# Moving the taps of Mamba's B and C in two parts, with a two-pass sum

### What is the reference?

```python
xBC = conv_general_dilated(xBC_ncl, conv_w, padding=[(D_CONV - 1, 0)], feature_group_count=CONV_DIM, ...)   # 4 taps
xBC = silu(xBC + conv_b)
x, Bm, Cm = xBC[..., :half], xBC[..., half:half + 16], xBC[..., half + 16:]
...
x = x + 0.5 * ffn(layernorm(x));  x = x + mamba(layernorm(x));  x = x + 0.5 * ffn(layernorm(x))
```

### What does the change do?

ScalarE now rounds the product to the high part (float32r), VectorE makes the low part as product minus high part, both parts are shifted by four transfers each, and the sum is two float32r matmuls, one for each part, with a float32r copy of `sum_taps` that ScalarE makes once. The two `taps` tiles lie in two buffers of the FFN stages (`h[0]` and `h[1]`). In the loop the low part stands behind the statistics of y on VectorE. `wait_taps` on TensorE, ahead of the next writer of the product's bank, now waits for the low part in place of the copy.

```diff
+        sb("sum_r", [P, (BLOCKS + 1) * STATE], F32R)
...
         act.activation(self.R["after_r"][:, :], self.R["after"], ACT.Copy)
+        act.activation(self.R["sum_r"][:, :], self.R["sum_taps"], ACT.Copy)
...
-    taps, moved = sb("taps", [P, L]), sb("moved", [P, L])
-    (taps_moved,) = sems("taps_moved")
+    taps = [one[:, :].bitcast(F32R) for one in spare]
+    moved = [sb(f"moved_{k}", [P, L], F32R) for k in ("hi", "lo")]
+    high_moved, low_moved, low_made = sems("high_moved low_moved low_made")
...
             for k in range(TAPS):
                 rows = slice(k * 2 * STATE, (k + 1) * 2 * STATE)
-                sp.dma_start(moved[rows, PAD - k:], taps[rows, 0:L - PAD + k]).then_inc(taps_moved, 16)
+                sp.dma_start(moved[0][rows, PAD - k:].bitcast(F32), taps[0][rows, 0:L - PAD + k].bitcast(F32)).then_inc(high_moved, 16)
+            sp.wait_ge(low_made, s + 1)
+            for k in range(TAPS):
+                rows = slice(k * 2 * STATE, (k + 1) * 2 * STATE)
+                sp.dma_start(moved[1][rows, PAD - k:].bitcast(F32), taps[1][rows, 0:L - PAD + k].bitcast(F32)).then_inc(low_moved, 16)
...
-                act.wait_ge(taps_moved, s * TAPS * 16)
-            act.activation(taps[:, :], bank[:, :], ACT.Copy).then_inc(taps_copied, 1)
+                act.wait_ge(high_moved, s * TAPS * 16)
+            act.activation(taps[0], bank[:, :], ACT.Copy).then_inc(taps_copied, 1)
...
+        def taps_low(s, bank=PTAPS):
+
+            now(dve, taps_copied, s)
+            if not isinstance(s, int) or s:
+                dve.wait_ge(low_moved, s * TAPS * 16)
+            dve.tensor_tensor(taps[1], bank[:, :], taps[0], ALU.subtract).then_inc(low_made, 1)
...
             g.own.link(g.square())
             rate()
+            taps_low(0, first_taps)
             for k in range(len(ARTANH) - 1, -1, -1):
...
             y_stats(s - 1, 3)
+            taps_low(s + 1)
             time_lines(g, s, p, True)
...
-            pe.wait_ge(taps_moved, s * TAPS * 16 + TAPS * 16)
-            pe.matmul(PBC[0:NC + STATE, :], R["sum_taps"], moved[:, :], start=True, stop=True).then_inc(bc_ready, 1)
+            pe.wait_ge(high_moved, s * TAPS * 16 + TAPS * 16)
+            pe.matmul(PBC[0:NC + STATE, :], R["sum_r"][:, :], moved[0][:, :], start=True, stop=False)
+            pe.wait_ge(low_moved, s * TAPS * 16 + TAPS * 16)
+            pe.matmul(PBC[0:NC + STATE, :], R["sum_r"][:, :], moved[1][:, :], start=False, stop=True).then_inc(bc_ready, 1)
...
-            now(pe, taps_copied, s)
+            pe.wait_ge(low_made, s + 1)
...
     m.masked_product(0, 1)
+    m.taps_low(1)
     m.z_stats(0)
...
-        mamba = mamba_stage(nc, R, ctx, signals, norms[1], loading)
+        mamba = mamba_stage(nc, R, ctx, signals, norms[1], loading, tiles.h[0:2])
```

More of the change, by code:

```diff
@@ L977, in start, with mamba_stage @@
             engine.sem_inc(one, 1)
-def mamba_stage(nc, R, ctx, signals, norm, loading):
+def mamba_stage(nc, R, ctx, signals, norm, loading, spare):
     X, bk = R["X"], R["bank"]
@@ L1084, in clear @@
                 pool.memset(xl[p][:, 0:PAD].bitcast(F32), 0.0)
-            pool.memset(moved[:, 0:PAD], 0.0)
+            for part in moved:
+                pool.memset(part[:, 0:PAD].bitcast(F32), 0.0)
             pool.memset(carry[:, :, 0:1], 0.0)
@@ L1408, in clear, with first_times @@
             dve.memset(mv2[:, :, 2], EPS)
-        def first_times(g, rate, rate_made):
+        def first_times(g, rate, rate_made, first_taps):
             g.own.link(g.plus_two())
@@ L1552, in vector @@
         o = Ops()
-        (o.clear, o.x_low, o.first_times, o.block_decays, o.states_part, o.y_sum, o.y_stats, o.y_moments, o.y_variance,
+        (o.clear, o.taps_low, o.x_low, o.first_times, o.block_decays, o.states_part, o.y_sum, o.y_stats, o.y_moments, o.y_variance,
          o.z_stats, o.residual, o.xdt_product, o.xdec_product, o.b_of_chunks, o.g_masked, o.scan, o.masked_product,
          o.begin_times, o.first_time_lines, o.step) = (
-             clear, x_low, first_times, block_decays, states_part, y_sum, y_stats, y_moments, y_variance, z_stats, residual,
+             clear, taps_low, x_low, first_times, block_decays, states_part, y_sum, y_stats, y_moments, y_variance, z_stats, residual,
              xdt_product, xdec_product, b_of_chunks, g_masked, scan, masked_product, begin_times, first_time_lines, step)
@@ L2118, in vector_program @@
     weights.vector_out(dve)
-    m.first_times(g, lambda: weights.vector_rate(dve), lambda: dve.wait_ge(weights.rate_ready, 2))
+    m.first_times(g, lambda: weights.vector_rate(dve), lambda: dve.wait_ge(weights.rate_ready, 2), ffn1.PG[0])
     weights.vector_centre(dve)
```

### What does the profiler show before the change?

How to read it: one execution, slowest core, us unless ns; L and a number is a source line. 1 busy time by engine, 2 the same in 40 slices (tenths; PEclk the granted TensorE clock), 3 DMA queues, 4 the chain that set the end, 5 groups by cost and what they waited for, 6 DMA issues and landing times. The chain is left out here.

```text
span 403.4 us, 9161 instructions
## 1 busy us (share of the span) xinstructions
PE 386.3 (96%) x2567; PEld 310.6 (77%) x2567; DVE 329.1 (82%) x1168; ACT 282.1 (70%) x583; POOL 229.1 (57%) x269
## 2 busy tenths in 40 slices
PE   6999999999999988999999999999999999999994
PEld 2777877878877867888888888888768877877783
DVE  6599899899897875877878686868698898889873
ACT  3667666666578786979888796989466676666662
POOL 5266656656665456736465654554266747566661
PEclk9799999999999998999999998999999999999998
DMA  8700000000000100101001010100000000000001
GB/s 207 187 4 0 2 2 0 0 0 0 0 1 2 26 14 14 28 3 28 14 12 26 0 26 0 27 0 2 2 0 8 22 26 26 0 26 26 23 3 54
DMA packets 16169, 8.47 MB, mean 21 GB/s; under 512 B 5512, under 2 KB 15760, under 8 KB 16144
## 3 DMA queue, kind: packets, MB, share of 16 engines
q1 hardware_dynamic: 15712, 8.09, 8.1%
q10 hardware_dynamic: 432, 0.09, 0.1%
HBM read 3.98 MB, written 2.10 MB: 15 GB/s over the span
## 5 line engine op out<-in xcount | busy, mean ns | idle before, releaser
L362 POOL TENSOR_TENSOR ffn_hl<-ffn_h,ffn_hh 128x512 fp32r<-128x512 f32 x78 | 100.6, 1290 | 65.1 <-ACT ffn_hh L397 65.1
L389 ACT ACTIVATE ffn_sil<-bank 128x512 f32<-128x512 f32 x80 | 47.7, 596 | 64.9 <-PE bank L66 64.7
L397 ACT ACTIVATE ffn_hh<-ffn_h 128x512 fp32r<-128x512 f32 x80 | 50.3, 629 | 7.2 <-DVE ffn_h L443 5.7
L443 DVE TENSOR_TENSOR ffn_h<-ffn_pr,bank 128x512 f32<-128x512 f32 x64 | 43.6, 681 | 5.1 <-issue 1.5
L436 DVE TENSOR_TENSOR ffn_pr<-ffn_sil,bank 128x512 f32<-128x512 f32 x64 | 43.3, 676 | 4.3 <-ACT ffn_sil L389 4.3
L1228 ACT ACTIVATE m_XB<-m_xdt 32x128 f32<-32x128 f32 x128 | 39.3, 307 | 3.2 <-DVE m_xdt L1428 1.7
L64 PE MATMUL bank<-ffn_hh,wd_hi 128*128 128x512 f32 x80 | 36.0, 450 | 0.9 <-POOL ffn_hl L362 0.9
L64 PE MATMUL bank<-ffn_xh,wg_hi 128*128 128x512 f32 x80 | 32.9, 411 | 0.1
L64 PE MATMUL bank<-ffn_xh,wu_hi 128*128 128x512 f32 x80 | 31.8, 397 | 0.0
L66 PE MATMUL bank<-ffn_xh,wg_lo 128*128 128x512 f32 x80 | 31.8, 397 | 0.0
L65 PE MATMUL bank<-ffn_xl,wg_hi 128*128 128x512 f32 x80 | 31.7, 397 | 0.0
(11 more groups left out here) (246 smaller groups left out, 1110.1 us busy)
## 6 DMA issues: line engine op xcount, KB each, us to landing
X<-L_attn_u SPq DMA_DIRECT2D x8, 256.0 KB, 5.0
out<-X SPq DMA_DIRECT2D x8, 256.0 KB, 2.3
m_moved<-m_taps SPq DMA_DIRECT2D x8, 64.0 KB, 2.0
m_moved<-m_taps SPq DMA_DIRECT2D x8, 63.9 KB, 2.0
m_moved<-m_taps SPq DMA_DIRECT2D x8, 63.8 KB, 2.0
m_moved<-m_taps SPq DMA_DIRECT2D x8, 63.6 KB, 1.9
const<-constants SPq DMA_DIRECT2D x1, 454.0 KB
wg_in<-L_ffn_routed_w SPq DMA_DIRECT2D x1, 256.0 KB, 4.3
```

The costliest lines, as they stand in the source:

```text
L362: pool.tensor_tensor(hl[c][:, :], h[c][:, :], hh[c][:, :], ALU.subtract).then_inc(self.hl_ready, 1)
L389: act.activation(sil[b][:, :], self.PG[b][:, :], ACT.Silu).then_inc(self.sil_ready, 1)
L397: act.activation(hh[c][:, :], h[c][:, :], ACT.Copy).then_inc(self.hh_ready, 1)
L443: dve.tensor_tensor(h[c][:, :], pr[b][:, :], PB[:, :], ALU.mult).then_inc(self.h_ready, 1)
```

### What were the times without the change?

| | |
|---|---|
| time, median of 3 runs | 404.12 us (403.17 to 404.15) |
| profiled execution | 405.27 us, span 403.4 us |
| PE busy | 386.3 us (96%) |
| DVE busy | 329.1 us (82%) |
| ACT busy | 282.1 us (70%) |
| POOL busy | 229.1 us (57%) |

### Faster or slower?

Change in run time: +1.0%.

The changed kernel takes 407.33 us (median of 5, 405.57 to 411.63) against 404.02 us (403.05 to 404.15): ratio 1.0102, 95% interval 1.0065 to 1.0139, so it is slower by about 1%. The profiled execution took 405.57 us with a span of 403.8 us, only 0.4 us over the span of before; but TensorE's mean granted clock was 0.993 in it and 0.981 in the profile of before, so the two spans don't show the cost. The times of this kernel go with that clock (span 403.8 us at a mean of 0.993, 405.4 at 0.989, 407.2 at 0.980, 409.7 at 0.973).

What follows compares the result with a forecast made beforehand. The prediction took the Mamba loop as a ring through all engines, bounded by whichever delivers last. It summed 404.1 + 3.9 (steps) + 1.5 (first sum) = 409.5, less 0.3 (last sum): 409.2 us, between 405.8 and 412.2.

Steps and rivals of the forecast that it cites:

- The passes saved on TensorE are worth nothing: In the Mamba loop: two passes in place of four save at most 0.5 us, ahead of a wait for xc, counted as nothing.
- the turn of xc: On TensorE in each step: said to wait for xc, ready from ScalarE at 199.80; the turn starts at 199.94.
- VectorE's 0.69 us goes into each step nearly whole, 3.9 us over six steps: VectorE's added difference lies on the loop's ring: each step grows by 0.6 to 0.7 us, 3.9 us over six steps.
- A stretch without waits: VectorE from the statistics of y to xdt at 201.29: claimed free of waits, so the added 0.69 us difference delays xdt.
- The first sum is held back 1.5 us by the four added transfers: Start of the stage: four more transfers delay the second pass about 2.5 us; less saved passes and slack, 1.5 us.
- The last sum gives back 0.3 us: Last sum, behind the loop: the saved passes take 0.3 us off the total.
- The rival: TensorE paces the stage and eight sums give back 0.45 us each: Whole stage: VectorE's extra work falls into its waits, eight sums save 0.45 us each, 400.5 us; chance of faster 0.06.

### Why the forecast of a slower kernel held, and which terms were off

The kernel is slower by 3.3 us (404.02 to 407.33 us; ratio 1.0102, 1.0065 to 1.0139). The main cause is VectorE's added operation, which makes the low part: it stands on the ring of waits that each Mamba step is (a chain through several engines that comes back to the first), and a step at full clock grows from 18.27-18.49 to 18.60-18.87 us, 0.38 us on average and some 1.9 us in five steps. At the start of the stage the same operation costs another 0.6 us. The second cause is the first sum of the stage, whose second pass waits 1.20 us for the four added transfers; with the passes saved, that sum takes 1.0 us more. The forecast was 409.2 us, 1.9 us above the measured time, mostly by the cost of a step.

- *The passes saved on TensorE are worth nothing.* Right in a step, beside VectorE's operation. TensorE's sum fell from 0.86 to 0.46 us, and a wait of 0.30 us for xc from ScalarE appeared behind the next product. With four passes put back into the changed kernel the steps were 18.60 to 18.90 us, as with two. With VectorE's operation taken away the two passes are worth 0.1 us of their 0.4 in a step (18.32 against 18.42 us, the first four loop steps on average). That fits the trace of before: the prediction called the turn of xc a wait, but no wait was recorded there, and TensorE came to it 0.14 us after xc was ready. The kernel with eight transfers and two passes, without the operation on VectorE and without the wait at the first sum, came out level with before (0.9999, 0.9978 to 1.0019).
- *VectorE's 0.69 us goes into each step nearly whole, 3.9 us over six steps.* The mechanism was right, the size was not: this is the term that was off. The operation pushes the next instruction back by 0.59 us, but the moments of y behind it had waited 0.16 us for their statistics, and the operation fills that wait; 0.44 us arrive at xdt (the product of x and the time steps, which marks a step), and 0.38 at the next step. "A stretch without waits" was read from busy times that touch each other; the gap between two starts (0.36 us for an instruction of 0.17) showed the wait. With the operation taken out of the steps they were back at 18.15 to 18.45 us, and with the operation alone added to the kernel before they were 18.61 to 18.88 us. This is the test of the steps in both directions. The times show it less: without the operation in the steps the kernel still took 407.25 us, with a mean granted clock of 0.978 to 0.982 in every execution.
- *The first sum is held back 1.5 us by the four added transfers.* The stretch from the last low part of the FFN ahead of the stage to the first xdt did grow by 1.6 us (10.72 to 12.32), but this is in part luck. The transfers, less the saved passes, are 1.0 us of it: the first sum holds TensorE for 1.96 us in place of 0.92. The other 0.6 us are VectorE's operation, which also stands at the start of the stage, where the prediction did not count it; with that operation alone added to the kernel before the stretch was 11.31 us. With the first sum made of the high part alone, in one pass and without the wait, it was 10.66 us, and the kernel stood at 1.0053 times before (1.0021 to 1.0085) in place of 1.0102. Later sums don't wait for transfers.
- *The last sum gives back 0.3 us.* The last step, which has no added operation, fell from 17.08 to 16.90 us, 0.18 us.
- *The rival: TensorE paces the stage and eight sums give back 0.45 us each.* It fell. Two more passes in each sum changed no step with VectorE's operation by over 0.04 us.
- *What the prediction left out: TensorE's clock.* It is granted at two levels, 1.00 (2.4 GHz) and 0.50 (1.2 GHz), and the rows show falls of 3 us and more that come at other places in each profile. A step with such a fall took 20.39 us in place of 18.85. The profile before has falls at 8, 152 and 240 us, that of after only at 139 us, which hides most of the cost in that pair of spans (403.4 and 403.8 us). With VectorE's operation in the steps alone the times went from 403.2 to 415.3 us, and without it anywhere from 400.7 to 408.5; but the kernel before went from 402.2 to 411.7 us beside them, so the scatter is not the operation's alone. Behind the added wait at the first sum the clock of the changed kernel was at half for 3.4 us:

```profile
138.00:139.00 1.00, 1.00 (x12) 1.00 (x11) 0.92 (x2) 0.96 (x3) 1.00 (x2) 1.00 0.00 0
139.00:140.00 1.00, 1.00 (x7) 0.88 (x5) 0.93 (x4) 1.00 (x1) 1.00 (x2) 0.51 0.00 0
...
142.00:143.00 1.00, 1.00 (x9) 0.88 (x9) 0.81 (x4) 0.96 (x4) 0.92 (x3) 0.78 0.00 0
```

(microseconds of the changed kernel; the last column but two is the granted clock.) But it fell there as well with the wait taken away, at about 139 us, so the wait is not shown to be the cause. What makes the clock fall stays open. So does why the kernel before took 414.1 us (four executions, 408.3 to 420.1) with the operation alone added, where steps and start account for some 3 us: its profile has four falls, and those of the slower executions were not seen. The Trainium skill, TensorE: Matmul & The Clock Gate, Part 1, names these two clocks as the two states of its table and says that activity of TensorE releases the slow one; the rows of 0.50 and 1.00 agree with the two levels.

### What carries over to other kernels?

Where each step is a ring through several engines, an engine that looks 96% busy can still have its saved time end in the next wait, and an operation moved to another engine costs what is left of it when the ring closes, not its length. It costs that at every place where it stands, at the start of the stage too. Read that from starts: a short instruction followed by a gap before the next dependent start is a wait that an inserted operation can fill. Compare steps at full clock, not two spans, when the granted clock falls at different places in the two profiles.

### What did the runs show of the hardware that was not expected?

With VectorE's operation added in the steps alone, the same program ran between 403.2 and 415.3 us in 12 executions, and its fastest execution had a granted clock of 0.997, without a fall from 10 to 399 us. A single fall of TensorE to half clock in the middle of the stage cost about 1.5 us of a step of 18.9 us. With all of VectorE's operations added to the kernel before, one such fall came within the microsecond from 187 us, right behind a microsecond in which TensorE's (modelled) busy share was 1.00.
